# Causal masks after all score products of a head, rows gathered in runs, and a share of the probability split moved from VectorE to GpSimd

### What does this kernel compute?

```python
xn = _layernorm(x)
scores = einsum('bhnd,bhmd->bhnm', Q, K) / sqrt(8)
scores = scores + power_law_mask(N, 0.25)          # layer 1: -inf above the diagonal only
out = einsum('bhnm,bhmd->bhnd', softmax(scores), V) @ Wo + bo
...
top_v, top_i = top_k(xn @ router_w.T, 2)           # 2 of 8 experts per token
y = sum of the two experts' outputs, weighted by softmax(top_v)
x = x + out * silu(y)
```

### What was edited?

In `max_scores` and (for layer 1) `scores` all score products of a head are issued first and the mask products after them, so that the semaphore waits for all parts come before the first mask; layer 3's decay products likewise go behind all four score products. The 512-column piece of `p_lo` is computed by GpSimd, at the end of its work for each head, under a semaphore of its own. GpSimd computes the normalisation's reciprocal deviation before its fills instead of after them. Rows of a tile (`xs`) and of a block (`y_two`) are laid on the partitions so that each partition reads 2 or 4 neighbouring rows of DRAM; the table of target rows follows.

```diff
@@ sync: loads of tiles and of the experts' rows
-                               .rearrange("(h p) c -> p h c", p=P)).then_inc(xs_in[u].sem, 16)
+                               .rearrange("(p h) c -> p h c", p=P)).then_inc(xs_in[u].sem, 16)
...
-            halves = y_rows[0:Y_ROWS, :].rearrange("(w k i p) c -> w k p i c", w=2, k=B, p=P)
+            halves = y_rows[0:Y_ROWS, :].rearrange("(w k p i) c -> w k p i c", w=2, k=B, p=P)
@@ gpsimd: these two steps now stand ahead of the loop of fills
+            for n in range(2):
+                c = slice(n * HALF, (n + 1) * HALF)
+                pool.wait_ge(mv, (n + 1) * HALF)
+                pool.tensor_scalar(var_eps[:, c], mean_var[:, c, 1], LN_EPS, 1.0, ALU.add,
+                                   ALU.mult).then_inc(var, 1)
+                pool.wait_ge(var, n + 1)
+                pool.tensor_tensor(rstd[:, c], var_eps[:, c], g["minus_half"][:, 0:HALF],
+                                   ALU.pow).then_inc(rs, 1)
@@ gpsimd
+            def lower_end(k, h):
+
+                lo, end_at = HALVES[1]
+                pool.wait_ge(s["p_hi"].sem, s["p_hi"].now(k, 2 * h + 2))
+                pool.tensor_tensor(p_lo[:, h % 2, lo:end_at], probs[:, h % 2, lo:end_at],
+                                   p_hi[:, h % 2, lo:end_at].bitcast(F32), ALU.subtract)\
+                    .then_inc(s["p_lo_end"].sem, 1)
...
                     elif h == 1 and b < B - 1:
                         block_in(b + 1)
+                    lower_end(b, h)
@@ scalar, exps
-                        act.wait_ge(s["p_lo"].sem, s["p_lo"].now(b, 2 * h - 2))
+                        act.wait_ge(s["p_lo"].sem, s["p_lo"].now(b, h - 1))
+                        act.wait_ge(s["p_lo_end"].sem, s["p_lo_end"].now(b, h - 1))
@@ vector, lower
-                for k, (lo, end_at) in enumerate(HALVES):
-                    dve.wait_ge(s["p_hi"].sem, s["p_hi"].now(b, 2 * h + k + 1))
-                    dve.tensor_tensor(p_lo[:, h % 2, lo:end_at], probs[:, h % 2, lo:end_at],
-                                      p_hi[:, h % 2, lo:end_at].bitcast(F32), ALU.subtract)\
-                        .then_inc(s["p_lo"].sem, 1)
+                lo, end_at = HALVES[0]
+                dve.wait_ge(s["p_hi"].sem, s["p_hi"].now(b, 2 * h + 1))
+                dve.tensor_tensor(p_lo[:, h % 2, lo:end_at], probs[:, h % 2, lo:end_at],
+                                  p_hi[:, h % 2, lo:end_at].bitcast(F32), ALU.subtract)\
+                    .then_inc(s["p_lo"].sem, 1)
@@ tensor, max_scores
+                outs = []
                 for part, pieces in enumerate(MAX_PARTS):
                     out = turn(k - ahead, parts, "max", ahead, h, part)
+                    outs.append(out)
                     for i, lo, n in pieces:
                         n = max(n, 256)
                         pe.matmul(out[:, lo:lo + n], qm[0:96, h % QM, i * P:(i + 1) * P],
-                                  k4[0:96, gr, 0:n], start=True, stop=False)
+                                  k4[0:96, gr, 0:n], start=lo == 0, stop=False,
+                                  skip_group_check=True)
+                for out, pieces in zip(outs, MAX_PARTS):
+                    for i, lo, n in pieces:
                         last = pe.matmul(out[:, lo + i * P:lo + (i + 1) * P], g["ident_bf"][:, :],
-                                         g["causal_q"][:, :], start=False, stop=True)
+                                         g["causal_q"][:, :], start=False, stop=True,
+                                         skip_group_check=True)
                     last.then_inc(s["max_ps"].sem, 1)
@@ tensor, scores: one loop over all products, then one over all masks (or decay products)
+                blocks = [(0, 0, 0, T), (1, 1, 0, T - P), (2, 3, 0, 256), (2, 2, 256, 256)]
+                for c, kb, lo, n in blocks:
+                    if kb != 2:
+                        pe.wait_ge(s["probs"].sem, s["probs"].now(b, 3 * (h - 1) + c + 1))
+                    pe.matmul(bank[c][:, lo:lo + n], k4[:, gr, kb * P:(kb + 1) * P],
+                              qm[:, h % QM, T - n:T], start=lo == 0, stop=False,
+                              skip_group_check=True)
+                for c, kb, lo, n in blocks:
...
+                    if kb != 3:
+                        last.then_inc(s["s_ps"].sem, 1)
@@ tensor, times_values
-                    pe.wait_ge(s["p_lo"].sem, s["p_lo"].now(k, 2 * h + 1 + n // 2))
+                    part = s["p_lo_end"] if n >= 2 else s["p_lo"]
+                    pe.wait_ge(part.sem, part.now(k, h + 1))
```

More of the change, by code:

```diff
@@ L324, in softmax_layer @@
                     max_ps=48, neg_max=64, maxT=4, max_t=4, qm_max=16, s_ps=48, probs=48, p_hi=32,
-                    p_lo=32, pv=16, den_ln=4, den_inv=4, o_t=4, s_ps_out=1, s_tok=1, xnT_ps=1,
+                    p_lo=16, p_lo_end=16, pv=16, den_ln=4, den_inv=4, o_t=4, s_ps_out=1, s_tok=1, xnT_ps=1,
                     xn_b=1, xnT=1, xnT_hi=1, xnT_lo=1)
@@ L395, in _ @@
         def _(pool):
+            HALF = TOKENS // 2
+            for n in range(2):
[6 more added lines that the diff above has]
+                                   ALU.pow).then_inc(rs, 1)
             fills = [(k4[96:P, :, :].bitcast(F32), 1.0), (qm[96:P, :, :].bitcast(F32), 0.0),
@@ L405, in _ @@
                     pool.wait_ge(setup, n)
+                else:
+                    pool.wait_ge(rs, 2)
                 pool.memset(tile, value).then_inc(setup, 1)
[L407 to L415, removed]
             pool.wait_ge(wqk_split, 1)
@@ L469, in _ @@
                             pool.wait_ge(s["qm"].sem, s["qm"].now(b, hh + 1))
+                        else:
+                            pool.wait_ge(s["p_lo_end"].sem, s["p_lo_end"].now(b, h))
                         pool.wait_ge(scattered, 16 * 2 * (b * NB + h // 4 + 1))
@@ L1061, in scores @@
                 pe.wait_ge(s["qm_max"].sem, s["qm_max"].now(b, h + 1))
[L1062 to L1080, removed]
@@ new lines, in scores @@
+                blocks = [(0, 0, 0, T), (1, 1, 0, T - P), (2, 3, 0, 256), (2, 2, 256, 256)]
[6 more added lines that the diff above has]
+                for c, kb, lo, n in blocks:
+                    if power_law:
+                        at = 0 if kb == 3 else P
+                        pe.matmul(bank[c][:, lo:lo + n], g["ident_r"][:, :],
+                                  g["decay_hi"][:, at:at + n], start=False, stop=False,
+                                  skip_group_check=True)
+                        last = pe.matmul(bank[c][:, lo:lo + n], g["ident_r"][:, :],
+                                         g["decay_lo"][:, at:at + n], start=False, stop=True,
+                                         skip_group_check=True)
+                    else:
+                        at = lo + (P if kb == 3 else 0)
+                        last = pe.matmul(bank[c][:, at:at + P], g["ident_bf"][:, :],
+                                         g["causal_k"][:, :], start=False, stop=True,
+                                         skip_group_check=True)
+                    if kb != 3:
+                        last.then_inc(s["s_ps"].sem, 1)
@@ L2103, in constants @@
         "c_tables": np.concatenate([np.broadcast_to(x, (P, x.size)) for x in tables]
-                                   + [np.arange(TOKENS)[None, :] * P + p[:, None]],
+                                   + [np.arange(TOKENS)[None, :] // NB * T + np.arange(TOKENS)[None, :] % NB
+                                      + NB * p[:, None]],
                                    1).astype(np.float32),
```

### What does the profiler show before the change?

One profiled execution on the slowest core, in us unless ns is written; L12 is line 12 of the kernel. 1 busy time (PEld: TensorE's weight loads), 2 busy tenths in 40 slices (PEclk: granted clock), 3 DMA queues, 4 the chain that ended last, 5 costly groups with the idle time before them and its releaser, 6 DMA issues. The chain is left out here.

```text
span 2767.6 us, 48693 instructions
## 1 busy us (share of the span) xinstructions
PE 2336.5 (84%) x13550; PEld 1908.5 (69%) x13551; DVE 2088.9 (75%) x3911; ACT 1474.2 (53%) x2771; POOL 1129.2 (41%) x1117
## 2 busy tenths in 40 slices
PE   3888888885899999998973777757999999998993
PEld 2555555554677777777972565646888888888993
DVE  5777777775899999995445677776888888886443
ACT  2333333332677778776542323323777777776662
POOL 3222222223455555553543333342444454543443
PEclk9899999996899999999996888867999999999996
DMA  6100000001100000001221000010000000000223
GB/s 245 53 0 0 0 0 0 0 0 43 38 10 9 9 8 7 9 9 41 76 82 45 0 0 0 0 51 33 10 8 9 6 9 6 9 7 17 67 71 109
DMA packets 66056, 75.76 MB, mean 27 GB/s; under 512 B 8950, under 2 KB 59638, under 8 KB 65014
## 3 DMA queue, kind: packets, MB, share of 16 engines
q1 hardware_dynamic: 52540, 52.84, 5.9%
q0 software_dynamic: 9216, 19.94, 2.2%
q10 hardware_dynamic: 4224, 2.10, 0.3%
HBM read 52.83 MB, written 35.00 MB: 32 GB/s over the span
## 5 line engine op out<-in xcount | busy, mean ns | idle before, releaser
L833 DVE TENSOR_REDUCE neg_max<-psum 128x1 f32<-128x512 f32 (+3 forms) x1024 | 430.2, 480 | 80.5 <-PE psum L1046 77.4
L848 DVE TENSOR_TENSOR p_lo<-probs,p_hi 128x896 fp32r<-128x896 f32 (+1 forms) x512 | 467.9, 953 | 15.8 <-ACT p_hi L563 13.9
L556 ACT ACTIVATE probs<-psum 128x384 f32<-128x384 f32 (+1 forms) x768 | 362.3, 526 | 143.9 <-PE psum L1074 84.6
L440 POOL TENSOR_SCALAR qm<-q,head_mask 16x512 fp32r<-16x512 f32 x256 | 186.6, 739 | 529.5 <-ACT q L535 331.7
L563 ACT ACTIVATE p_hi<-probs 128x896 fp32r<-128x896 f32 (+1 forms) x512 | 376.8, 791 | 0.8
L1044 PE MATMUL psum<-k,qm 96*128 96x256 f32 (+2 forms) x1024 | 327.8, 402 | 35.9 <-DVE neg_max L833 20.1
L1092 PE MATMUL psum<-p_hi,vs 128*128 128x256 f32 (+2 forms) x1024 | 340.2, 343 | 5.2 <-DVE p_lo L848 4.9
L1067 PE MATMUL psum<-qm,k 128*128 128x256 f32 (+2 forms) x1024 | 327.1, 364 | 0.0
L431 POOL TENSOR_SCALAR qm<-q,head_mask 96x512 fp32r<-96x512 f32 x256 | 277.6, 1087 | 95.9 <-DVE q L793 81.9
L1094 PE MATMUL psum<-p_lo,vs 128*128 128x256 f32 (+2 forms) x1024 | 307.9, 323 | 0.0
L487 POOL DMA_INDIRECT y_rows<-o_t,to_row x160 | 154.8, 968 | 209.5 <-ACT o_t L631 182.3
(11 more groups left out here) (271 smaller groups left out, 5676.0 us busy)
## 6 DMA issues: line engine op xcount, KB each, us to landing
xs<-sorted SPq DMA_DIRECT2D x84, 144.0 KB
probs<-y_rows SPq DMA_DIRECT2D x32, 256.0 KB, 3.1
wup<-l_wup SPq DMA_DIRECT2D x2, 2048.0 KB, 7.9
wdn<-l_wdn SPq DMA_DIRECT2D x2, 2048.0 KB, 7.8
y_rows<-o_t,to_row POOLq DMA_INDIRECT x160, 2.2
stage<-l_wup SPq DMA_DIRECT2D x17, 128.0 KB, 2.2
x_res<-L_attn_x ACTq DMA_DIRECT2D x8, 256.0 KB, 6.7
sorted<-tok,place POOLq DMA_INDIRECT x128
```

The lines of the kernel that those rows point to most:

```text
L440: pool.tensor_scalar(qm[96:112, h % QM, :], q4[96:112, gr, :].bitcast(F32), g["head_mask"][96:112, h:h + 1], 1.0, ALU.mult, ALU.mult).then ...
L556: act.activation(probs[:, h % 2, at:at + n], bank[c][:, lo:lo + n], ACT.Exp, scale=float(HD) ** -0.5).then_inc(s["probs"].sem, 1)
L833: dve.tensor_reduce(neg_max[:, i, 96 + h:97 + h], src[:, lo:lo + n], AX.X, ALU.max, negate=True).then_inc(s["neg_max"].sem, 1)
L848: dve.tensor_tensor(p_lo[:, h % 2, lo:end_at], probs[:, h % 2, lo:end_at], p_hi[:, h % 2, lo:end_at].bitcast(F32), ALU.subtract)\
```

### How fast was the old version?

| what | value |
|---|---|
| time, median of 3 | 2772.21 us |
| profiled execution: time, span | 2769.34 us, 2767.6 us |
| TensorE (PE) busy | 2336.5 us, 84% |
| VectorE (DVE) busy | 2088.9 us, 75% |
| ScalarE (ACT) busy | 1474.2 us, 53% |
| GpSimd (POOL) busy | 1129.2 us, 41% |
| L848, subtraction to `p_lo` on DVE | 512 instructions, 467.9 us |
| L1046, masks of the maxima's scores on PE | 1024 instructions, 238.7 us |
| DMA queue q1 | 52540 packets, 52.84 MB |

### What was predicted before the run?

TensorE was taken to set attention's pace (busy 293 of 300 us in layer 1, all 300 in layer 3). Layer 1 about 0, layer 3 minus 12, earlier normalisation and longer runs minus 8 each gave 2744 us, range 2705 to 2785.

### Did it help?

The kernel now needs 2.4% more time.

The kernel got slower: 2837.27 us against 2772.02 us, a ratio of 1.0236 with a 95% interval of 1.0217 to 1.0254. The forecast was 2744 us with a range of 2705 to 2785 us, so a gain; the time lies 52 us above the upper end of that range.

What follows compares the result with a forecast made beforehand.

Steps and rivals of the forecast that it cites:

- the saving of grouped masks: Attention's score products: grouping four masks saves 0.1 to 0.2 us per group, 26 to 51 us layer 1, 13 to 26 layer 3.
- GpSimd's lag: Attention: GpSimd's in-order subtraction behind masked maxima stalls TensorE, giving back 30 to 50 us in layer 1, some 8 in layer 3.
- The two small terms: Start of the softmax layers and gathered rows: earlier normalisation and longer runs save 8 us each, both estimates.
- The slow case: Attention: GpSimd stays behind for three heads in four, 2.4 us lost per four heads, about 2795 us; chance of slower 0.22.

### Why was the prediction wrong?

**The main cause.** Giving GpSimd the last 512 columns of each head's low part is what made the kernel slower: that part alone took 2839 us, against 2772 us before and 2837 us for the whole change. It costs 89 us against the changed kernel with nobody computing these columns (2748 us), and the relief of VectorE that it was to buy is worth 22 us when it is free (2749 us, with the masks in their old places). Of the 89 us, 32 come from the time on GpSimd's queue alone (about the same time spent on filling a spare tile with zeros: 2780 us), 35 from the subtraction in place of the fills (2816 us with TensorE not waiting for it), which reads SBUF beside VectorE, and 22 from TensorE's wait for the result.

**The step that failed.** The sum set the saving of grouped masks, 39 to 77 us, against GpSimd's lag, 38 to 58 us, and came out near zero. The first term failed most: with the masks grouped and nothing else changed the kernel took 2793 us, so 21 us were lost instead of some 58 gained. The second was too small: GpSimd's piece as the only change cost 67 us, 53 us in layer 1's attention and 11 us in layer 3's, against 30 to 50 and 8 us. The two small terms gave 6 us instead of 16. Alone the parts add up to 81 us lost, the whole change lost 65 us, so the losses overlap.

**Step 1: what a grouped mask saves.** The forecast put it at 0.1 to 0.2 us per group, 26 to 51 us in layer 1. The size was right, at its upper end: where nothing waits, a group of the second product fell from 1.07 to 0.86 us and one of the maxima from 1.15 to 0.95 us. Its reason, the change between two kinds of weights, is not the whole of it: a mask behind a product that follows another product starts 15 to 27 ns late, and only the mask behind a product that follows a mask some 100 ns. The step from the saving to the time failed. VectorE was busy 417 of 429 us in that stage, so TensorE's free time had nowhere to go. The grouped masks alone made the kernel 21 us slower (2793 us). Grouping those of the maxima's scores alone did that (2794 us): all three of their banks must now be free before the first row maximum can start, and VectorE, already full, waited 25.9 us for TensorE in six blocks, where it had waited 3.9 us. In layer 3, where TensorE is always busy, 128 groups of the maxima fell from 1.07 to 0.865 us each, 26 us together, and attention only from 631.0 us to 629.6 us. Two runs point to the late start of the row maxima there too: with only two of the three parts grouped a group takes 0.93 us, and attention 620.8 us (630.9 us without that grouping); with all three grouped and VectorE relieved of the 512 columns it takes 622.4 us.

**Step 2: GpSimd's lag.** The forecast saw the mechanism: the subtraction behind two masked maxima that wait for ScalarE's copy. It counted a stall of about 1 us in every fourth head, with something inherited, and 30 to 50 us for layer 1. The stall is there, up to 1.2 us at a time, and in six blocks of layer 1 it delayed TensorE's products with the values by 49 us. But it was taken as a delay on an engine with room, from 165 busy of 300 us. Much of the idle time was not room, for GpSimd spent it on a wait that its own order keeps forcing on it: in six blocks 179 us of 429 us stood ahead of the masked maxima. With 130 us of work added, 81 us of that wait remained while TensorE was already waiting for GpSimd, and with the fills 68 us. So only about 100 us had been room. These waits depend on TensorE in turn, so the two run in a loop, and the delay comes out at whichever signal is next: with TensorE not waiting for the piece at all, it waited for masked queries instead (32 us in six blocks), and the time was still 2816 us. That the queue is the limit is shown for layer 1 alone: fills of about the same length cost 29.6 us of its attention and 0.8 us of layer 3's. Putting the subtraction ahead of the masked maxima gained 11 us; GpSimd then waited 61.5 us for ScalarE's rounded exponentials instead.

**Step 3: the price of the subtraction on VectorE's side.** The forecast had no term for it. VectorE's 896-column subtraction took 1185 ns before, and 1622 ns with GpSimd's piece as the only change. So of the 71 us that six blocks of layer 1 gave up on VectorE (96 times 741 ns), 42 us came back there (96 times 437 ns). In the whole change it took 1266 ns and 8 us came back; there VectorE was left idle instead, 83 of 460 us against 12 of 429 us before. The Trainium skill, in SBUF — State Buffer, section Who interferes with whom, says that a VectorE instruction with two SBUF inputs contends with a GpSimd instruction that reads SBUF, not with one that only writes it, that the contention is an exclusive lock, and that the order of issue decides who waits. The trace agrees: in six blocks of layer 1 of the changed kernel 36 of the 96 pieces met no GpSimd masking or subtraction and took 1.08 us, and the 60 that began while one was under way ended 0.94 us (masking) or 0.96 us (subtraction) after its end, in the median; 37 pieces that began during a fill, in the run with fills, took 1.08 us. With GpSimd's piece as the only change, 18 of the 96 pieces found a masking with the subtraction right behind it, waited for both, and took 3.3 us.

**Step 4: the two small terms.** Both were put at 8 us. The reciprocal deviation ahead of the fills gave 4 us (0.9982, interval 0.9971 to 0.9993), since the normalisations then ran beside the fills and took twice as long (15.9 instead of 8.0 us). The rows in runs gave 2 us, not told apart from none (0.9990, interval 0.9979 to 1.0002).

**The slow case.** The forecast's strongest way to a slower run named GpSimd's lag and gave 2795 us, 42 us less than measured. Its 2.4 us per four heads are 77 us over layer 1's 128 heads, which gives 2849 us when nothing is taken off, close to the 2839 us of GpSimd's piece alone; to come to 2795 us it needed some 54 us of savings elsewhere. The masks' part of these, the largest, did not come: grouped alone they cost 21 us.

**What stays open.** The 89 us were split by adding GpSimd's time, its reading and TensorE's wait in this order; in another order the shares of 32, 35 and 22 us could differ. The 35 us are shown as the difference between subtracting and filling; that all of it is the lock is argued, not shown. The durations go that way (VectorE's piece 1255 against 1135 ns, GpSimd's maskings of 96x512 queries 1056 against 922 ns). But in layer 1's attention of the profiled execution with the subtraction TensorE's clock stood at its lower level, 1.2 GHz, in seven stretches of 3.4 us, and with fills in none; groups of four heads at the same place in a block took 17.3 us with such a stretch and 16.2 us in the one case without, so up to some 8 of the 35 us can be the clock. In layer 3 the granted clock was 0.998 or more in both, and there the difference was 8.2 us of attention.

### What carries over to other kernels?

Before work is handed to an engine that looks half idle, ask how much of its idle time is room and how much is a wait that its own order keeps forcing on it: here GpSimd was idle for 196 us in 429 us of layer 1, 179 us of it ahead of one signal, and of that only about 100 us gave way to 130 us of new work. Fills of a spare tile put in the place of the new work showed this: 30 us lost in layer 1's attention, 1 us in layer 3's. Ask also what starts later when a signal is put off: here VectorE was busy 417 of 429 us, so time saved on TensorE was worth nothing there, and with all masks grouped, and the row maxima later for it, the kernel took 21 us more; grouping two of three parts in layer 3 kept the start early and gained 10 us of its attention. Test the parts of a combined change alone: three of them gained 7 us together, and the other two turned that into 65 us lost.

### What did the runs show of the hardware?

A 128x128 bf16 mask product between fp32 products started 81 to 104 ns (means) after the columns before it were through; in a row of four the masks started 9 ns after, and all four passed in 0.21 us. The first of such a row, though also a bf16 product behind an fp32 one, started only 15 ns after. So the price is not that of one change of type: a mask behind a product that itself stood behind a mask started 98 to 110 ns late (means by columns, kernel before), one behind a product that stood behind another fp32 product 15 to 27 ns late (medians, both kernels). Grouping is worth some 50 ns net per mask, 0.2 us per group of four. Why the alternation costs this is open.

GpSimd's two maskings of queries took between 0.68 and 1.93 us in six blocks of layer 1 of the kernel before, with a median of 0.70 us, and VectorE's 896-column subtraction 1.08 us alone and 1.85 us (median) in the 65 disturbed cases of the run with the subtraction ahead of the masked maxima. So the mean of such a row holds only beside the work that it was measured beside: that subtraction's was 1135 ns beside fills, 1185 ns before, 1266 ns after, and 1622 and 1695 ns in two variants.

Fills did hold up another VectorE operation. With the deviation ahead of the fills, four of the 32 normalisations of 128x128 took 3.5 to 3.7 us, two beside each of two fills of 3.5 to 3.6 us, where each had taken 0.34 us before.
